# Local attention in blocks of 32 queries by 64 keys, plain fp32 scores, and the second last FFN in two halves

### Which function is being tuned?

```python
# x: 2 batches x 1024 tokens x 128; 16 query heads, 4 key/value heads, head size 8, window 32
a = x + global_latent_attn(rmsnorm(x, norm1_w), ...)  # causal softmax attention, k and v from a latent of 32
a = a + local_gqa_attn(rmsnorm(a, norm2_w), ...)      # mask: 0 <= i - j < 32
# both: rope on q and k, then q and k normalised by head, softmax(q k / sqrt(8)) v, heads merged, @ wo
x = layernorm(x + a)
h = relu(x @ Wq1.T + b1)          # Wq1, Wq2: weights rounded to -1, 0, 1 by their mean magnitude
x = layernorm(x + h @ Wq2.T + b2) # hidden layer of 512
```

### Which lines change?

A local fill is now two tiles instead of one. Its scores are blocks of 32 queries by 64 keys, two blocks one above the other on the 128 partitions, four places of 128 columns in each of the four groups' banks. Scores are plain fp32 instead of fp32r with split parts, so keys (repeated for the four heads) go from PSUM straight into `k_stack`, and queries by four copies of one PSUM bank, each scaled by a column `head_rows` that is 1 on one head's rows and 0 elsewhere (steps QX and QY, two copies each, on DVE for L0 and L1, on ScalarE for L2, L3a and L3b). The local stack transfers (KD, QD0, QD1) and the second query transpose Q1 of the local chains are gone. GpSimd writes the local values into two layouts, and the shifted one is copied by DMA by 32 rows. The FFN of chunk 2 runs as F2a and F2b, of two tiles each. The order lists of all engines are new; the masks of the local attention are made later, and the local fills of chunk 0 stand behind the global ones of chunk 2. Of the diff, the core:

```diff
 FILL_UNITS = """
     c0p0 c0p0 c0p0 c0p0 c0p0 c0p1 c0p1 c0p1 c0p1 c0p1 c1p0 c1p0 c1p0 c1p0 c1p0 c1p0 c1p0 c1p0 c1p0 c1p0 c1p0 c1p0 c1p0
-    c1p1 c1p1 c1p1 c1p1 c1p1 c1p1 c1p1 c1p1 c1p1 c1p1 c1p1 c1p1 c1p1 l0t0 l0t1 l0t2 l0t3 c2p0 c2p0 c2p0 c2p0 c2p0 c2p1
-    c2p1 c2p1 c2p1 c2p1 c3p0 c3p0 c3p0 c3p0 c3p0 c3p0 c3p0 c3p0 c3p0 c3p0 c3p0 c3p0 c3p0 c3p1 c3p1 c3p1 c3p1 c3p1 c3p1
-    c3p1 c3p1 c3p1 c3p1 c3p1 c3p1 c3p1 l1t0 l1t1 l1t2 l1t3 l2t0 l2t1 l2t2 l2t3 l3t0 l3t1 l3t2 l3t3
+    c1p1 c1p1 c1p1 c1p1 c1p1 c1p1 c1p1 c1p1 c1p1 c1p1 c1p1 c1p1 c1p1 c2p0 c2p0 c2p0 c2p0 c2p0 c2p1 c2p1 c2p1 c2p1 c2p1
+    l0t0 l0t1 c3p0 c3p0 c3p0 c3p0 c3p0 c3p0 c3p0 c3p0 c3p0 c3p0 c3p0 c3p0 c3p0 c3p1 c3p1 c3p1 c3p1 c3p1 c3p1 c3p1 c3p1
+    c3p1 c3p1 c3p1 c3p1 c3p1 l1t0 l1t1 l2t0 l2t1 l3t0 l3t1
...
-            taken[bank] += 1
+            taken[bank] += 2 if token[:4] == "Q0.L" else 1
...
+LOCAL_PLACES = (((slice(0, 64), 0), (slice(64, 128), 1)),
+                ((slice(96, 128), 0), (slice(0, 32), 0), (slice(32, 64), 1), (slice(64, 96), 1)))
...
+        v_turn = sb("v_turn", [P, CT, KV_HEADS, 32])
+        place = sb("place", [P, 4])
+        q_stack = [sb(f"q_stack{i}", [P, GROUP, CHUNK], F32R if i < 2 else F32) for i in range(4)]
+        k_stack = {"G": pair("k_stack_g", [P, SEQ], F32R), "L": pair("k_stack_l", [P, WIN + SEQ])}
+        head_rows = sb("head_rows", [P, GROUP])
...
                     sp.wait_ge(v_done, RANK[f"VS.{chain}"])
                     n = tiles if first + tiles < KT else tiles - 1
-                    sp.dma_start(v_shift[b][HALF:P, first:first + tiles, :, :], v_own[b][0:HALF, first:first + tiles, :, :])\
-                        .then_inc(v_shifted, 16)
-                    sp.dma_start(v_shift[b][0:HALF, first + 1:first + 1 + n, :, :], v_own[b][HALF:P, first:first + n, :, :])\
-                        .then_inc(v_shifted, 16)
+                    at = first_tile(chain) % CT
+                    sp.dma_start(v_shift[b][WIN:P, first:first + tiles, :, :], v_turn[0:P - WIN, at:at + tiles, :, :])\
+                        .then_inc(v_shifted[chain], 16)
...
-                    places = ((v_even, 0), (v_odd, 2 * HD)) if chain[0] == "G" else ((v_own, 0),)
-                    for v, col in places:
-                        ins = nc.gpsimd.tensor_tensor(v[c // 2][:, to, :, col:col + HD], src, by, ALU.mult)
+                    if chain[0] == "G":
+                        for v, col in ((v_even, 0), (v_odd, 2 * HD)):
+                            ins = nc.gpsimd.tensor_tensor(v[c // 2][:, to, :, col:col + HD], src, by, ALU.mult)
+                    else:
+                        for old in list(v_shifted)[:list(v_shifted).index(chain)]:
+                            if old[:2] != chain[:2]:
+                                pool.wait_ge(v_shifted[old], 32)
+                        link(nc.gpsimd.tensor_tensor(src, src, by, ALU.mult))
+                        at = slice(first_tile(chain) % CT, first_tile(chain) % CT + tiles)
+                        for n, v in ((1, v_turn[:, at]), (0, v_own[c // 2][:, to])):
+                            for second in range(2):
+                                col = 2 * HD * second
+                                ins = nc.gpsimd.tensor_scalar(v[:, :, :, col:col + HD], src,
+                                                              place[:, 2 * n + second:2 * n + second + 1], None, ALU.mult)
                     ins.then_inc(v_done, 1)
...
+            elif what == "K" and chain[0] == "L":
+                at = WIN + (first_tile(chain) % KT) * P
+                dst = k_stack["L"][int(chain[1]) // 2][:, at:at + width]
...
+        def part_heads(engine, kind, chain):
+            bank, ordinal, _, total, _ = SIDE[f"Q0.{chain}"]
+            before = STACK_BEFORE.get(chain[:2])
+            if before:
+                engine.wait_ge(scored, 2 * (max(fills_of(before[-1])) + 1))
+            if kind == "QY":
+                engine.wait_ge(read[bank], total - 1)
+            else:
+                engine.wait_ge(filled[bank], ordinal)
+            at, width = (first_tile(chain) % CT) * P, n_tiles(chain) * P
+            for h in (0, 1) if kind == "QX" else (2, 3):
+                dst, rows = q_stack[stack_slot(chain)][:, h, at:at + width], head_rows[:, h:h + 1]
+                if engine is nc.scalar:
+                    ins = nc.scalar.activation(dst, ps[:, bank, 0:width], ACT.Copy, scale=rows)
+                else:
+                    ins = nc.vector.tensor_scalar(dst, ps[:, bank, 0:width], rows, None, ALU.mult)
+            ins.then_inc(read[bank], 1)
...
+                    both = t[:, :, :].rearrange("p b (h c) -> p b h c", c=16)
+                    inv = sums_inv[:, :].rearrange("p (b h) -> p b h", h=2)
+                    link(nc.vector.reciprocal(inv, both[:, :, :, HD]))
                     if unit.local:
-                        to = heads_out[1]
-                        link(nc.vector.reciprocal(sums_inv[:, 0:16], t[:, :, HD]))
-                        nc.vector.tensor_tensor(to[:, 4 * unit.part:4 * unit.part + 4, :, :].rearrange("p b h d -> p (b h) d"),
-                                                t[:, :, 0:HD], sums_inv[:, 0:16].unsqueeze(2).broadcast_to([P, 16, HD]),
-                                                ALU.mult).then_inc(heads_done, 1)
+                        to = heads_out[1][:, 8 * unit.part:8 * unit.part + 8, :, :].rearrange("p (t a w) h d -> p t a (w h) d", t=2, a=2)
+                        for a in range(2):
+                            ins = nc.vector.tensor_tensor(
+                                to[:, :, a, :, :], both[:, :, a, 0:HD].rearrange("p (t n) d -> p t n d", t=2),
+                                inv[:, :, a].rearrange("p (t n) -> p t n", t=2).unsqueeze(3).broadcast_to([P, 2, 8, HD]), ALU.mult)
+                        ins.then_inc(heads_done, 1)
...
+                    by_head = "p (h g d) -> p g h d" if n == "G" else "p (g h d) -> p g h d"
+                    nc.vector.tensor_scalar(w_in[n][:, 0:QW].rearrange(by_head, h=GROUP, g=KV_HEADS),
...
+                    if chain[0] == "L":
+                        if kind == "N2":
+                            for t in range(tiles):
+                                keys = of[:, t, HEADS:QKH, :].unsqueeze(2).broadcast_to([P, KV_HEADS, GROUP, HD])
+                                ins = nc.vector.tensor_tensor(
+                                    parts_k[:, t, :].rearrange("p (g h d) -> p g h d", g=KV_HEADS, h=GROUP), keys,
+                                    y[:, t, HEADS:QKH].unsqueeze(2).unsqueeze(3).broadcast_to([P, KV_HEADS, GROUP, HD]), ALU.mult)
+                            ins.then_inc(k_split, 1)
+                        else:
+                            normal(parts_q[:, 0:tiles, 0:QW], slice(0, HEADS), HEADS).then_inc(q_split, 1)
...
-                    pe.wait_ge(k_stacked[chain][0], 16 * 2)
-                    for half in range(2) if unit.local else (unit.part,):
-                        pe.wait_ge(q_stacked[chain][half], 16 * 4)
                     if unit.local:
-                        pe.wait_ge(masks_twice, 3 * 16)
+                        evacuated(f"K.{chain}")
+                        evacuated(f"Q0.{chain}")
+                        pe.wait_ge(masks_copied, 6 * 16)
+                        pe.wait_ge(v_clear, unit.batch + 1)
+                    else:
+                        pe.wait_ge(k_stacked[chain][0], 16 * 2)
+                        pe.wait_ge(q_stacked[chain][unit.part], 16 * 4)
                 if unit.local:
-                    tile = unit.qc * CT + unit.part
-
                     for g in groups:
-                        half = slice(HALF * (g % 2), HALF * (g % 2) + HALF)
-                        if tile:
-                            nc.tensor.matmul(ps[:, banks[g], :], band[1][half, :], one_hot[half, :], start=True, stop=False)
-                        else:
-                            for n in range(2):
-                                nc.tensor.matmul(ps[:, banks[g], n * 256:(n + 1) * 256], band[n][half, :],
-                                                 one_hot[half, n * 256:(n + 1) * 256], start=n == 0, stop=False)
-                    for n in range(2):
-                        window = 2 * tile + n
-                        key = max(0, HALF * (window - 1))
-                        tok = unit.part * P + n * HALF
+                        nc.tensor.matmul(ps[:, banks[g], :], band[rows[g], :], one_hot[rows[g], :], start=True, stop=False)
+                    for tile, early in ((t, e) for t in range(2) for e in range(2)):
+                        at = (2 * tile + early) * P
                         for g in groups:
-                            moving = q[rows[g], :, tok:tok + HALF].rearrange("p h (b q) -> p b h q", q=32)
-                            ins = nc.tensor.matmul(ps[:, banks[g], n * 256:(n + 1) * 256], k[rows[g], key:key + P], moving,
-                                                   start=False, stop=n == 1)
```

(97 more changed lines are left out.)

112 lines of the change are left out of this document (50 added, 62 removed).

### What did one profiled run look like?

How to read it: one execution, slowest core, us unless ns; L and a number is a source line. 1 busy time by engine, 2 the same in 40 slices (tenths; PEclk the granted TensorE clock), 3 DMA queues, 4 the chain that set the end, 5 groups by cost and what they waited for, 6 DMA issues and landing times.

```text
span 277.6 us, 5887 instructions
## 1 busy us (share of the span) xinstructions
PE 233.6 (84%) x2095; PEld 114.0 (41%) x2095; DVE 169.3 (61%) x554; ACT 205.7 (74%) x286; POOL 75.9 (27%) x163
## 2 busy tenths in 40 slices
PE   5974978998888969879988799998885989968991
PEld 3641433431342225425532143543343644643771
DVE  1696871585077104996777023154898699785965
ACT  4237685899999988897999999789874477625351
POOL 8511744221430061076620250006401102010100
PEclk9996898999999999989999999999999599999998
DMA  6534260000261710004401053001036031311011
GB/s 172 144 70 122 48 143 4 0 2 0 48 143 39 166 26 2 2 0 89 102 2 33 2 116 79 0 0 40 0 78 151 4 76 41 71 40 38 1 40 38
DMA packets 16284, 15.08 MB, mean 54 GB/s; under 512 B 4416, under 2 KB 11328, under 8 KB 16256
## 3 DMA queue, kind: packets, MB, share of 16 engines
q1 hardware_dynamic: 15664, 14.37, 22.4%
q10 hardware_dynamic: 592, 0.34, 0.5%
HBM read 2.09 MB, written 1.05 MB: 11 GB/s over the span
## 4 chain that ended last, share of the span: by engine, by line
PE 45%; ACT 19%; DVE 14%; issue 12%; DMA 3%; POOL 2%; SPq 2%; ACTq 0%; DVEq 0%
ACT probs L591 17%; PE ps L955 12%; PE ps L1043 6%; PE ps L925 5%; PE ps L962 5%; PE ps L1051 4%; PE ps L951 3%; PE ps L1034 3%; PE ps L1019 2%; DMA q_stack<-turned_q 2%; PE ps L918 2%; PE ps L907 2%; SPq L353 2%; POOL probs L499 2%; DVE acc_t L674 1%
## 5 line engine op out<-in xcount | busy, mean ns | idle before, releaser
L591 ACT ACTIVATE probs<-ps 128x1024 f32<-128x1024 f32 x176 | 169.0, 1035 | 28.9 <-PE ps L925 15.0
L499 POOL TENSOR_SCALAR_AFFINE_SELECT probs<-probs 128x256 f32<-128x256 f32 (+1 forms) x112 | 50.2, 463 | 99.0 <-ACT probs L591 98.0
L955 PE MATMUL ps<-probs,v_even 128*32 128x512 f32 (+3 forms) x384 | 41.0, 513 | 9.7 <-POOL probs L499 5.8
L955 PE MATMUL ps<-probs,v_odd 128*32 128x512 f32 (+3 forms) x384 | 40.7, 510 | 3.0 <-ACT probs L591 2.5
L925 PE MATMUL ps<-q_stack,k_stack_g 32*128 32x512 f32 (+3 forms) x384 | 37.5, 424 | 5.6 <-ACT probs L591 3.7
L925 PEld LDWEIGHTS ps<-q_stack,k_stack_g 32*128 32x128 f32 x384 | 17.1, 189 | 47.4 <-ACT probs L591 40.0
L726 DVE COPY v_raw<-ps 128x64 f32<-128x64 f32 x16 | 3.6, 222 | 29.0 <-PE ps L1019 29.0
L1043 PE MATMUL ps<-x_t,w1q 128*128 128x512 f32 (+1 forms) x40 | 17.2, 533 | 2.8 <-ACT probs L591 2.3
L674 DVE STREAM_TRANSPOSE acc_t<-ps 128x512 f32<-128x512 f32 x24 | 17.1, 711 | 4.1 <-PE ps L951 2.2
L955 PEld LDWEIGHTS ps<-probs,v_even 128*32 128x32 f32 x384 | 9.4, 110 | 22.6 <-ACT probs L591 13.1
L1051 PE MATMUL ps<-w2q,h_t 128*128 128x128 f32 x128 | 16.7, 281 | 0.3 <-ACT h_t L569 0.2
(11 more groups left out here) (117 smaller groups left out, 341.2 us busy)
## 6 DMA issues: line engine op xcount, KB each, us to landing
q_stack<-turned_q SPq DMA_DIRECT2D x54, 128.0 KB, 2.4
x<-in_L_attn_hidden SPq DMA_DIRECT2D x4, 256.0 KB, 4.0
k_stack_g<-turned_k SPq DMA_DIRECT2D x8, 128.0 KB, 2.3
q_stack<-turned_q SPq DMA_DIRECT2D x16, 64.0 KB, 2.0
k_stack_l<-turned_k SPq DMA_DIRECT2D x6, 128.0 KB, 2.4
out<-x SPq DMA_DIRECT2D x3, 256.0 KB, 2.3
v_shift<-v_own SPq DMA_DIRECT2D x5, 128.0 KB, 2.2
w1n<-in_L_ffn_W SPq DMA_DIRECT2D x1, 256.0 KB, 3.0
```

The lines of the kernel that those rows point to most:

```text
L499: ins = nc.gpsimd.affine_select(out=blk, in_=blk, compare_op=ALU.is_ge, fill=0.0, base=0, pattern=[[0, len(run)], [1, P]], channel_multipl ...
L591: nc.scalar.activation(probs[step % RING][:, :, :], ps[:, bank:bank + 2, :], ACT.Exp, scale=SCALE)\
L955: ins = nc.tensor.matmul(ps[rows, unit.bank, q0:q0 + width], (v_even, v_odd)[h][b][:, kt, g, :], p[:, g % 2, at:at + width], start=first a ...
```

### What were the times without the change?

| what | value |
|---|---|
| median of three runs | 280.31 us |
| the profiled execution, its own time and span | 279.39 us, 277.6 us |
| busy over the span | PE 233.6 us (84%), ACT 205.7 (74%), DVE 169.3 (61%), POOL 75.9 (27%) |
| busy from 60 to 180 us | PE 106.4 us, ACT 110.7 us |
| busy from 200 to 278 us | PE 61.3 us, DVE 60.9 us, ACT 40.1 us |
| chain that ended last, by engine | PE 45%, ACT 19%, DVE 14%, issue 12%, DMA 3% |
| local values from v_shift, x112 | 9.0 us |
| eight w2q instructions of 128 columns, in the chain | 1.09 us |

### What did the forecast say?

ScalarE's exps, with TensorE nearly full, were taken to pace the middle, and a chain across engines the tail. Terms: 280.3 - 2 - 6 - 5 - 1 + 1 + 1 = 268 us, range 259 to 278.

### Faster or slower?

New time over old: 0.942, so faster.

The changed kernel takes 262.25 us in the median of four runs (262.02 to 263.57), the kernel before beside it 279.65 us. The ratio is 0.942, with a 95% interval of 0.934 to 0.950: faster by 17.4 us. The profiled execution took 262.02 us, with a span of 260.3 us.

The account below looks back on a forecast made before the run.

Parts of the forecast that it names:

- a chain handed from engine to engine: After 200 us: no engine is full (PE 61.3 of 78, DVE 60.9); preparation, local attention and FFN follow one another.
- 6 us for the transfers: Tail chain, 239.33 to 246.76 us: 7.4 us of issue and flight go, four masked copies come; 6 us gained.
- 5 for the other work of DVE and ScalarE: In the chain: the smaller DVE and ACT work gives perhaps 5 us more gain.
- TensorE "about even": TensorE's work: 5 us more for scores, against halved value columns and 16 fewer transposes; it ends about even.
- 5 us more for the scores: TensorE's local scores: 512 plain fp32 instructions, taken between 16 us more and 6 less; 1 us counted in the tail.
- The side-by-side bound: Local scores on TensorE: if all eight of a place run together at 0.27 us, about 9 us, so 6 less.
- The values went from 19.8 to 13.2 us as forecast: Value matmuls on TensorE: columns halve, from 10.8 and 9.0 us to about 12.
- The middle: 60 to 180 us: 4 us of ScalarE's exps go, but TensorE has some 10% of room, so 2 us gained.
- 5 to 6 us less: DVE in the tail: six transposes of 0.71 us with reciprocals, and one query split of each chunk, go.
- The values written by GpSimd: Tail: the V copies on GpSimd get longer, which costs about 1 us.
- The halves of the second last FFN: Tail chain: splitting the second last FFN into halves gains 1 us.
- The way to the other side: Tail: TensorE gains 12 us of instruction-bound small matmuls and becomes the limit, V waits on GpSimd; 284 us; slower 0.07.

### Why the time fell into the predicted range, while the sum behind it did not hold

**The main cause.** The kernel gained 17.4 us (279.65 to 262.25) because the work of the local attention became smaller and the order lists of the engines were laid anew for it; in no run did one give the gain without the other. The changed computation in the old lists took 276.2 to 285.7 us beside 277.4 us of the kernel before. The kernel before in its own lists, with the local stack transfers and half of the local fills' work left out, took 275.8 us beside 277.8. In the new lists, putting the transfers back gave 288.3 us, and doing the fills' work twice gave 286.3 us. With both, the smaller work and the new lists, the tail (what lies behind the last global values) has 14.0 us less of TensorE's busy time and as much idle time as before, 17.1 us against 16.5, and is 13.4 us shorter. The lists are static: an engine whose next step is not ready does not take another. Work taken from one engine can become idle time there until the lists place other work into it: in the traced run with the old lists, of 283.4 us, TensorE was idle for 23.6 us of the tail.

**The time.** Predicted were 268 us, 259 to 278; it became 262.25. The direction and the place were right: 13.4 us of the gain lie behind the last global values, in the stretch that the prediction called a chain handed from engine to engine. That the time lies in the range is in part luck: the transfers were priced some 4 us too high, and against it TensorE, counted as about even, lost 14.0 us in the tail.

**The step that failed: adding up the terms.** The prediction subtracted 6 us for the transfers and 5 for the other work of DVE and ScalarE, each by its own rows, as if what leaves the chain leaves the time. With the transfers alone out of the kernel before, it took 276.3 us beside 277.8 (ratio 0.995, 0.990 to 0.999): about 1.5 us instead of 6. The 7.4 us of issue and flight were in the chain, but TensorE had other work listed beside them, values and the FFN, and was idle for 1.14 us of them. Its timeline in the kernel before (start, us, instructions, in brackets the idle time before and its releaser):

```profile
240.83 2.94 PE L1051 MATMUL ps<-w2q,h_t 128*128 128x128 f32 x24
...
244.71 1.16 PE L1051 MATMUL ps<-w2q,h_t 128*128 128x128 f32 x8
247.01 0.61 PE L907 MATMUL ps<-one_hot,band 64*128 64x512 bf16 x4 [1.14 <-DMA q_stack<-turned_q]
```

So the chain gave the length of the transfer, and the wait at its end gave what it was worth. With half the fills' work alone out, the ratio was 0.987, some 3 to 4 us. With both it was 0.985 (0.966 to 1.003). The prediction named the new lists in no term, and without them the smaller work hardly became time.

**TensorE "about even": wrong, in the good direction.** The prediction took 5 us more for the scores, between 16 more (61 ns for each instruction) and 6 less (eight side by side). Measured is 6.3 us less: 512 score instructions in 9.7 us of busy time, 19 ns apart, plus 3.2 us of masks, against 19.2 us. The side-by-side bound was the right one. The values went from 19.8 to 13.2 us as forecast, and 16 transposes took 2.8 us with them (10.7 to 7.9 us for the queries). TensorE's busy time fell by 17.5 us in all. This was not the main cause by itself, since the kernel with the old lists had the same scores and values and gained at best 1 us.

The Trainium skill's page "TensorEngine Tiling (Array Packing)", section "Tiling Modes", lists eight independent tiles of 32 by 64 and says that different tiles load weights and multiply in parallel. The trace agrees: 64 score instructions of a mean 278 ns in 1.14 us of the chain.

**The middle.** Predicted 2 us, measured 3.9 us ahead of the last global values. From 60 to 180 us ScalarE is as busy as before (110.9 and 110.7 us), so the 4 us of exps left the stretch but the stretch took other work in. In the old lists the same computation reached its last global values at 198.7 us, against 199.0 before, in its one traced run, which took 283.4 us: as far as that run shows, this part came with the lists too.

**DVE.** Predicted 5 to 6 us less; its busy time in the tail fell by 9.0 us. How dear it is depends on the lists: adding 10.6 us of local unit work to DVE in the changed kernel cost 11.5 us (273.7 us), while in the old lists, with half of the fills' exps, values and DVE work cut, only 3 to 4 us came back.

**The values written by GpSimd.** Predicted was 1 us more in the tail for the longer copies. GpSimd's busy time in the tail rose from 6.7 to 13.8 us, but no wait of TensorE for GpSimd stands in the changed kernel's tail, and no step of GpSimd in its chain there, so the trace shows no cost.

**The halves of the second last FFN.** Predicted 1 us, measured 2.4 us (264.6 us with that FFN whole, on another chip and with overlapping intervals): right in kind, and perhaps too small.

**The clock, which no term had.** Over the tail, TensorE's granted clock was 0.95 before and 0.97 after, but 0.84 with the transfers put back, and 0.81 with the changed work in the old lists, in the traced run of 283.4 us; the shortest run of that kernel, 276.2 us, had a mean of 0.956 over the whole run, and no trace tells of its tail. The two levels are 1.2 and 2.4 GHz; a stretch at 0.67, as from 210 to 220 us with the old lists, is mostly at the lower. With the transfers put back, TensorE was idle for 6.7 to 7.9 us in front of each of three groups of scores, and each of the groups then took 2.01 us instead of 1.21. That tail is 25.6 us longer than the changed kernel's, 19.5 of them TensorE's idle time and 6.1 more busy time for the same instructions. In the old lists, idle stretches of 1.39 and 2.36 us within 4 us came ahead of scores of 2.01 us. The kernel before had such a fall once in its tail, behind an idle stretch of 2.68 us, with 0.73 from 210 to 220 us; the kernel after has 1.00 from 200 to 250 us. First before, then after; behind the window and its length stand the busy us of PE, PEld, DVE, ACT and POOL, then the granted clock, the DMA share and GB/s:

```profile
210.00:220.00 10.00, 7.10 (x51) 5.02 (x50) 7.01 (x26) 3.62 (x8) 0.83 (x1) 0.73 0.40 87
220.00:230.00 10.00, 8.49 (x95) 3.97 (x94) 9.38 (x40) 6.77 (x13) 0.33 (x1) 0.92 0.24 55
```

```profile
210.00:220.00 10.00, 9.37 (x124) 5.94 (x109) 9.09 (x28) 5.95 (x11) 1.28 (x1) 1.00 0.01 2
220.00:230.00 10.00, 7.38 (x136) 6.49 (x139) 9.12 (x41) 5.71 (x16) 5.19 (x11) 1.00 0.11 29
```

So a long wait is paid twice, and this is part of why putting the transfers back in the new lists cost more than the whole gain. It does not explain the same for the fills' work done twice: the granted clock there was 0.962 over the whole run, against 0.967. Nor does the length of a gap alone settle when the clock falls: the changed kernel's tail has idle stretches of 1.40 and 1.96 us and stays at 1.00. How much of the gain the clock gives stays open. The page "TensorE: Matmul & The Clock Gate" of the Trainium skill, section "HAM oscillation — how this bites in real kernels", describes the same pattern, a wait for DMA behind which TensorE starts cold; with the transfers put back, the trace agrees, with 2.01 us for the scores behind each wait where they took 1.21.

**The way to the other side** that the prediction named was TensorE bound by small instructions while the values wait on GpSimd, 284 us. It did not come: TensorE is busy for 48.1 of the last 65.2 us, and never waits for GpSimd there.

**What stays open.** The old lists were carried over in one way only, without new tuning, in four runs of which the shortest has no trace, and that kernel also has the second last FFN whole (2.4 us) and the local fills of chunk 0 earlier. Which moves within the new lists gave the time, and how the gain splits between gaps and clock, was not tried. The new lists with the whole old work were not run either; putting the transfers or the fills' work back are only near to it, and bring waits of their own. The cheaper scores were not tried by themselves in either kernel.

### What carries over to other kernels?

In a kernel whose engines run static order lists, don't add up removed work: the same smaller work was worth at best 1 us in the old lists and 17 us in the new. Ask of each removed piece how long an engine really stood idle for it (here 1.14 us behind a transfer of 7.4 us), what stands next in the list of the engine that gets free, and whether it is ready. Test a part both ways, alone in the old kernel and undone in the new one: here 1.5 against 26 us for the transfers told that the parts don't add.

### What did the runs show of the hardware?

- Plain fp32 matmuls of 32 rows by 64 columns with 128 moving columns, dealt in turn over four row groups and two column halves, ran 64 instructions (two for each matmul) in 1.14 us, about 18 ns apart, though each lasts 278 ns. The 128-column global scores over four row groups were 61 ns apart (3.9 us for 64).
- Eight transfers issued in a row from one queue held the chain for about 4.3 us of issue, at 0.60 us each, before the last one's issue and flight of 1.9 us for half a chunk and 2.0 us for a whole one.
- Behind idle stretches of 6.7 to 7.9 us TensorE worked at the lower level: 2.01 us for what took 1.21 us elsewhere. In one run the same came behind idle stretches of 1.39 and 2.36 us, while in the changed kernel stretches of 1.40 and 1.96 us left the granted clock at 1.00.
